# Edge rows picked in two levels in PSUM, and the attention product on ScalarE instead of GpSimd

**Trace summary.** One profiled execution on the slowest core, in us unless ns is written; L12 is line 12 of the kernel. 1 busy time (PEld: TensorE's weight loads), 2 busy tenths in 40 slices (PEclk: granted clock), 3 DMA queues, 4 the chain that ended last, 5 costly groups with the idle time before them and its releaser, 6 DMA issues. The chain is left out here.

```text
span 2921.2 us, 63066 instructions
## 1 busy us (share of the span) xinstructions
PE 2275.8 (78%) x25655; PEld 1795.6 (61%) x25655; DVE 2246.4 (77%) x4534; ACT 1286.9 (44%) x1812; POOL 437.6 (15%) x464
## 2 busy tenths in 40 slices
PE   2787899277885558796989898999938949996678
PEld 1455578266774334796989898899926624332555
DVE  3899999988877258469999999999953852666478
ACT  0343479266772002554655555565514321334233
POOL 0000000000004600541101001010044400100046
PEclk9999999588996678897999999999958965998589
DMA  2888920000003100331232323223230000000000
GB/s 79 253 279 281 294 73 1 0 1 1 1 1 114 24 0 1 95 132 58 100 115 96 112 97 112 94 103 120 79 111 7 1 1 0 0 0 0 0 9 29
DMA packets 78590, 209.87 MB, mean 72 GB/s; under 512 B 22598, under 2 KB 40390, under 8 KB 74696
## 3 DMA queue, kind: packets, MB, share of 16 engines
q1 hardware_dynamic: 70024, 180.27, 19.2%
q10 hardware_dynamic: 2304, 25.17, 2.1%
q0 software_dynamic: 6144, 3.03, 0.7%
HBM read 170.24 MB, written 38.14 MB: 71 GB/s over the span
## 5 line engine op out<-in xcount | busy, mean ns | idle before, releaser
L1695 PE MATMUL s_row_ps<-s_table,s_hot 128*128 128x96 bf16 x18432 | 821.8, 210 | 89.1 <-DVE s_hot L1780 67.2
L1695 PEld LDWEIGHTS s_row_ps<-s_table,s_hot 128*128 128x128 bf16 x18432 | 817.2, 100 | 93.7 <-issue 71.1
L272 PE MATMUL s_dist_ps<-s_gap,s_pick 128*128 128x256 f32 x2048 | 498.8, 396 | 20.2 <-ACT s_gap L288 20.2
L288 ACT ACTIVATE s_gap<-s_query,s_negkey 128x256 f32<-128x256 f32 x1024 | 429.7, 503 | 143.1 <-PE s_dist_ps L272 132.3
L272 PEld LDWEIGHTS s_dist_ps<-s_gap,s_pick 128*128 128x128 f32 x2048 | 387.9, 195 | 128.3 <-ACT s_gap L288 55.3
L1792 DVE COPY_PREDICATED s_got<-s_masks,s_row_ps 128x128 f32<-128x128 uint8 x1536 | 317.1, 302 | 69.9 <-PE s_row_ps L1695 68.6
L1750 ACT ACTIVATE s_hot<-s_square,ones 128x2048 bf16<-128x2048 bf16 x128 | 255.9, 1999 | 184.1 <-PE s_row_ps L1695 183.9
L1744 ACT ACTIVATE s_square<-s_code,s_minus_name 128x2048 bf16<-128x2048 f16 x128 | 256.0, 2000 | 100.4 <-DMA s_code<-code_row 86.2
L1731 POOL TENSOR_TENSOR s_product<-s_got,s_att 128x1024 f32<-128x1024 f32 x32 | 83.3, 2605 | 760.7 <-DVE s_hot L1780 720.0
L1780 DVE TENSOR_SCALAR s_hot<-s_code,s_code_name 128x2048 bf16<-128x2048 f16 x256 | 181.9, 759 | 5.6 <-DMA s_code<-code_row 5.6
L673 DVE SCALAR_TENSOR_TENSOR s_kept<-s_hi,s_half_p,s_row_ps 128x1024 f16<-128x1024 uint8 x128 | 163.3, 1276 | 0.0
(11 more groups left out here) (454 smaller groups left out, 3193.5 us busy)
## 6 DMA issues: line engine op xcount, KB each, us to landing
s_lo<-lo_row SPq DMA_DIRECT2D x128, 512.0 KB, 5.6
s_code<-code_row SPq DMA_DIRECT2D x128, 512.0 KB
slot_rows<-s_rows ACTq DMA_DIRECT2D x16, 1536.0 KB, 5.3
s_hi<-hi_row SPq DMA_DIRECT2D x256, 64.0 KB, 4.0
s_words_i<-in_tokens SPq DMA_DIRECT2D x1, 4096.0 KB, 11.8
start_rows<-s_got SPq DMA_DIRECT2D x4, 1024.0 KB, 7.7
s_dst_rows<-start_rows SPq DMA_DIRECT2D x1, 4096.0 KB, 12.5
s_x_t<-x_rows SPq DMA_DIRECT2D x1, 4096.0 KB, 13.8
```

The lines of the kernel that those rows point to most:

```text
L272: nc.tensor.matmul(self.dist_ps[row % 2][:, :], self.pick[:, HALF - 1 - u:3 * HALF - 1 - u], self.gap[:, n % self.AHEAD], start=False, sto ...
L288: self.nc.scalar.activation(self.gap[:, n % self.AHEAD], self.query[:, row // 4], ACT.Relu, bias=self.negkey[:, n:n + 1]).then_inc(self.ga ...
L1695: last = nc.tensor.matmul(row_ps[half][:, k, 0:SLOTS * GF], hot[:, half, m, k * P:(k + 1) * P], table[:, s, m].rearrange("p k f -> p (k f) ...
```

**Starting point.**

| | before |
|---|---|
| median of 3 runs | 2922.18 us |
| profiled execution | 2922.97 us, span 2921.2 us |
| mean granted TensorE clock | 0.869 of full speed |
| TensorE (matmul) busy | 2275.8 us, 78% |
| VectorE busy | 2246.4 us, 77% |
| ScalarE busy | 1286.9 us, 44% |
| GpSimd busy | 437.6 us, 15% |
| first to last matmul of the aggregation (`row_ps`) | 1205.1 to 2116.0 us |

**Computes.**

```python
h = (x_flat @ W_gat).reshape(M, HEADS, NUM_EXPERTS)          # 4 heads x 4 experts = 16 numbers a node
a_src = (h * att_src).sum(-1)
a_dst = (h * att_dst).sum(-1)
e = jax.nn.leaky_relu(a_src[src] + a_dst[dst], negative_slope=0.2)
e_max = jax.ops.segment_max(e, dst, num_segments=M)
ee = jnp.exp(e - e_max[dst])
denom = jax.ops.segment_sum(ee, dst, num_segments=M)
alpha = ee / (denom[dst] + 1e-16)
msg = h[src] * alpha[:, :, None]
agg = jax.ops.segment_sum(msg, dst, num_segments=M)
```

**Patch.**

`take` now works in two levels. One masked copy for each half, from PSUM to PSUM, lays the upper three candidate rows (48 numbers) over the lower three where the slot is 3 or more; then one plain copy and two masked copies of 16 numbers bring the right one of the three that are left to `got`. The masks change with it: mask 0 says "slot is 3 or more", masks 1 and 2 say "slot modulo 3 is 1 or 2". A group takes 8 copies instead of 12, with the same number of elements. The product moves from GpSimd to ScalarE: instead of two operations of 128x1024 a block there are 16 of 128x128, one for each of the 16 numbers of a row, with stride 16 in `got` and `product`, in two sets of eight within ScalarE's loop over the groups.

```diff
--- before.py
+++ after.py
@@ -503,6 +503,7 @@
 
 KINDS_HI = 2 + 2 * BATCH
 SPLITS, GROUPS, SLOTS = 3, 3, 6
+PICKS = SLOTS // 2
 CODE_BITS = 12
 CODE_MID = 1472.0
 GC = 16
@@ -1575,7 +1576,7 @@
         sb = ctx.sb
 
         code_i, code = sb("code_i", [P, COLS], I32), sb("code", [P, COLS])
-        slot_i, slot = sb("slot_i", [P, COLS], I32), sb("slot", [P, COLS])
+        slot_i, slot, upper = sb("slot_i", [P, COLS], I32), sb("slot", [P, COLS]), sb("upper", [P, COLS])
         code_t = sb("code_t", [P, COLS], F16)
         turn_ps = [ctx.ps(f"turn_ps{j}", [P, 4, P]) for j in range(4)]
         step, ready, turned, copied, sent = (ctx.sem(s) for s in ("step", "ready", "turned", "copied", "sent"))
@@ -1592,7 +1593,12 @@
                 v.tensor_copy(code[:, :], code_i[:, :]).then_inc(ready, 1)
                 done.add(v.tensor_copy(slot[:, :], slot_i[:, :]))
                 done.wait(dve)
-                for k in range(SLOTS):
+                done.add(v.tensor_scalar(upper[:, :], slot[:, :], float(PICKS), None, ALU.is_ge))
+                done.wait(dve)
+                v.tensor_copy(masks[:, 0], upper[:, :])
+                done.add(v.scalar_tensor_tensor(slot[:, :], upper[:, :], -float(PICKS), slot[:, :], ALU.mult, ALU.add))
+                done.wait(dve)
+                for k in range(1, PICKS):
                     v.tensor_scalar(masks[:, k], slot[:, :], float(k), None, ALU.is_equal)
 
             @block.tensor
@@ -1720,16 +1726,6 @@
                 for t in range(TILES):
                     nc.gpsimd.indirect_dma_start(start_rows, bass.IndirectOffsetOnAxis(ap=start_i[:, t:t + 1], axis=0),
                                                  heads[:, t], None, bounds_check=EDGES - 1, oob_is_err=False).then_inc(sent, 16)
-                pool.wait_ge(loaded, 16)
-                for b in range(EDGE_BLOCKS):
-                    pool.wait_ge(taken, 2 + (b + 1) * PER_BLOCK)
-                    if b:
-                        pool.wait_ge(step, b * STEPS_B - STEPS_B + 1)
-                    for j in range(2):
-                        part = slice(j * EB // 2, (j + 1) * EB // 2)
-                        pool.wait_ge(hot_ready, (GROUPS - 1) * min(edges_at(b) + j, COL_GROUPS))
-                        nc.gpsimd.tensor_tensor(product[:, part], got[:, b % RING, part], att[:, :].unsqueeze(1).to_broadcast([P, EB // 2, GF]),
-                                                ALU.mult).then_inc(multiplied, 1)
 
             @block.scalar
             def _(act):
@@ -1753,11 +1749,22 @@
                 apart(0)
                 apart(1)
                 together(0)
+                def weigh(b, first):
+                    act.wait_ge(taken, 2 + (b + 1) * PER_BLOCK)
+                    if b:
+                        act.wait_ge(step, b * STEPS_B - STEPS_B + 1)
+                    for f in range(first, first + GF // 2):
+                        nc.scalar.activation(product[:, :, f], got[:, b % RING, :, f], ACT.Copy, scale=att[:, f:f + 1]).then_inc(multiplied, 1)
+
+                act.wait_ge(loaded, 16)
                 for g in range(edges_at(EDGE_BLOCKS - 1) + PER_BLOCK + 1):
                     if g + 2 < COL_GROUPS:
                         apart(g + 2)
                     if g + 1 < COL_GROUPS:
                         together(g + 1)
+                    for b in range(EDGE_BLOCKS):
+                        if g in (edges_at(b) - 2, edges_at(b) - 1):
+                            weigh(b, (g - edges_at(b) + 2) * GF // 2)
                     for b in range(EDGE_BLOCKS):
                         if g == edges_at(b) + PER_BLOCK:
                             store(b)
@@ -1783,25 +1790,32 @@
                     b, at = g // PER_BLOCK, g % PER_BLOCK * GC
                     dve.wait_ge(looked_up, g + 1)
                     if b >= RING and at == 0:
-                        dve.wait_ge(multiplied, 2 * (b - RING + 1))
+                        dve.wait_ge(multiplied, GF * (b - RING + 1))
                     HC = GC // 2
-                    for k in range(SLOTS):
+                    for k in range(PICKS + 1):
                         for s in range(2):
                             if k:
-                                dve.wait_ge(slots_taken, g * 2 * (SLOTS - 1) + 2 * k - 1 + s)
-                            last = v.copy_predicated(got[:, b % RING, at + s * HC:at + (s + 1) * HC],
-                                                     masks[:, k, g * GC + s * HC:g * GC + (s + 1) * HC].unsqueeze(2).to_broadcast([P, HC, GF]),
-                                                     row_ps[g % 2][:, s * HC:(s + 1) * HC, k * GF:(k + 1) * GF])
-                            if k < SLOTS - 1:
+                                dve.wait_ge(slots_taken, g * 2 * PICKS + 2 * k - 1 + s)
+                            new = got[:, b % RING, at + s * HC:at + (s + 1) * HC]
+                            rows_of = row_ps[g % 2][:, s * HC:(s + 1) * HC]
+                            mask = masks[:, max(k - 1, 0), g * GC + s * HC:g * GC + (s + 1) * HC].unsqueeze(2)
+                            if k == 0:
+                                last = v.copy_predicated(rows_of[:, :, 0:PICKS * GF], mask.to_broadcast([P, HC, PICKS * GF]),
+                                                         rows_of[:, :, PICKS * GF:SLOTS * GF])
+                            elif k == 1:
+                                last = v.tensor_copy(new, rows_of[:, :, 0:GF])
+                            else:
+                                last = v.copy_predicated(new, mask.to_broadcast([P, HC, GF]), rows_of[:, :, (k - 1) * GF:k * GF])
+                            if k < PICKS:
                                 last.then_inc(slots_taken, 1)
-                    dve.wait_ge(slots_taken, (g + 1) * 2 * (SLOTS - 1))
+                    dve.wait_ge(slots_taken, (g + 1) * 2 * PICKS)
                     last.then_inc(taken, 1)
 
                 def edge_step(b, n, done):
                     half, cols = b % 2, slice(b * EB, (b + 1) * EB)
                     g = got[:, b % RING]
                     if n == 0:
-                        dve.wait_ge(multiplied, 2 * (b + 1))
+                        dve.wait_ge(multiplied, GF * (b + 1))
                         done.add(v.tensor_reduce(head[:, :, :], product[:, :, :].rearrange("p c (h e) -> p c h e", h=GH), AX.X, ALU.add))
                         if b:
                             done.add(v.tensor_copy(peak[:, half, :, 0:1], peak[:, 1 - half, :, EB:EB + 1]))
@@ -2485,7 +2499,7 @@
             no_edges = s.sb("no_edges", [P, TILES])
             has_none, last_rows = s.sb("has_none", [P, 1]), s.sb("last_rows", [P, OUT])
             not_first, minus_low = s.sb("not_first", [P, COLS], BF16), s.sb("minus_low", [P, COLS], BF16)
-            masks = s.sb("masks", [P, SLOTS, COLS], U8)
+            masks = s.sb("masks", [P, PICKS, COLS], U8)
             table = s.sb("table", [P, SPLITS, GROUPS, SLOTS, GF], BF16)
             proj, own_score = s.sb("proj", [P, TILES, GF]), s.sb("own_score", [P, TILES, GH])
             heads = s.sb("heads", [P, TILES, GH])
```

**Forecast.** VectorE was taken as the aggregation's limit from 1350 to 2116 us, with TensorE the limit after the change. Savings of 78 us there and 4 us in the tail sum to 82 us, giving 2840 us; likely range 2818 to 2870 us.

**Effect.** The kernel now needs 2.4% less time.

The kernel after took 2853.65 us (median of 4 runs, 2843.09 to 2859.83) against 2921.66 us before (median of 4 runs, three of them those of the first table): a ratio of 0.9761, 95% interval 0.973 to 0.9792. The profiled execution took 2843.09 us, span 2841.3 us, 79.9 us less than before.

What follows compares the result with a forecast made beforehand.

Steps and rivals of the forecast that it cites:

- The slowing of the scans: Aggregation, VectorE: five scans beside GpSimd's product take 4.17 us, alone 2.07; 2.1 us for each of 32 products, 67 us.
- ScalarE's product: Aggregation, ScalarE: 16 small operations a block, each under 0.38 us, together under 6 us, in the engine's idle time.
- The takes: Aggregation, VectorE: eight copies for twelve, same elements, save about 0.3 us a group, 30 us over the last 110 groups.
- penalty for a masked copy inside PSUM: In the takes: none expected for the new destination, as in-place work in PSUM runs at 1.04 ns an element.
- the way to 2950 us: Aggregation: half-rate masked PSUM copies and ScalarE's strided products delaying one-hot tiles cost 0.9 us a group; slower given 0.05.
- TensorE as the next limit: Aggregation: with some 95 us of VectorE work gone, TensorE becomes the limit; 78 us saved there.
- the floor of the matmuls: Aggregation from 1350 us, TensorE: 109 groups at 6.1 us are 666 us, against 766 before.
- heavy VectorE step: Aggregation, once each block: VectorE's reduce and scores still hold TensorE now and then, keeping the saving at 78 us.
- the tail: After the aggregation's matmuls: the last products slow six scans; moving them saves 4 us.

**Why the prediction was right, and where it missed.**

**The outcome and its main cause.** The prediction was 2840 us, within 2818 to 2870 us: 82 us off, because GpSimd's product no longer slows VectorE's scans and a take needs fewer copies, up to the point where TensorE becomes the limit. The kernel took 2853.65 us, 68.0 us less than the 2921.66 us before (ratio 0.9761, interval 0.973 to 0.9792). Taking the product off GpSimd is the cause: with that move alone, and the twelve copies a group left as they were, the kernel took 2851.91 us (ratio 0.974, interval 0.9719 to 0.9761), all of the gain. With a product on GpSimd that used tiles of its own and that nobody waited for, put beside the kernel after, it took 2904.7 us, 51 us more, and five scans beside it took 4.15 us instead of 2.03 us.

**The slowing of the scans: right, and nearly so in size.** The prediction gave VectorE 2.1 us back for each of 32 products, 67 us in all. With the product moved alone, VectorE's instructions on the scans' tile are busy 163.1 us instead of 225.9, 62.8 us less, and five scans where the product used to start take 2.03 us instead of 4.17. What the sum lacked is that VectorE's own waits shrink too. Before, TensorE was idle 3.75 us once in each of the earlier blocks, its granted clock then read 0.50, and VectorE waited some 2.4 us for it at a later take; such waits were 22.0 us from 1350 us on, and 8.7 us with the product moved alone. So that move alone shortened the aggregation by 71.6 us, more than the VectorE time it freed.

A scan here reads two tiles in SBUF. The Trainium skill, "SBUF — State Buffer", section "Who interferes with whom", says that a VectorE instruction with two SBUF inputs contends with a GpSimd instruction that reads SBUF, and that the ports they share are an exclusive lock. The trace agrees: the 2.1 us lost are about the length of one GpSimd operation (2.4 us). By the same section ScalarE has ports of its own, and here, too, the trace agrees: with ScalarE's product at 1886.95 to 1890.39 us, the scans at 1888.15 us take 2.03 us.

**The takes: each saving nearly right, its worth in the total wrong.** The prediction gave four copies fewer 0.3 us a group and 30 us in all. A take fell from about 2.35 to 2.11-2.14 us, so 0.21 to 0.24 us. With the two-level choice alone the aggregation ended its matmuls 23.4 us earlier and the kernel took 2911.88 us, 12.6 us less (ratio 0.9961, interval 0.9947 to 0.9976). On top of the product's move its share is 6 to 11 us within the aggregation, since TensorE is then mostly the limit, and none that can be seen in the total: 2853.65 us with both parts against 2851.91 us with the product's move alone, and on another chip 2854.53 against 2845.1 us, with ratios to the kernel before whose intervals overlap (0.9743 to 0.9771 and 0.9722 to 0.9756). No penalty for a masked copy inside PSUM was forecast, and there is none: 384 elements took 0.555 us, against 0.298 us for 128 from PSUM to SBUF, 1.0 ns for each further element. So the half rate there that the way to 2950 us needed did not come.

**TensorE as the next limit: right.** The prediction counted 666 us as the floor of the matmuls from 1350 us on, and 78 us saved of 766 there; the last matmul came 84.7 us earlier, which leaves 681 us. TensorE was busy 506 of 525 us and then 156.6 of 160, and waited 18.7 us in eleven pieces for VectorE's one-hot tiles, as the prediction expected now and then behind a heavy VectorE step. With a third of the matmuls left out, this stretch shrank by only 25 us of 696 and TensorE waited 162 us: both engines are near their limit. One reading of the prediction was wrong: it counted 5,290 matmuls from 1875 to 2116 us and called a few records missing. The trace has 5,185 there and all 18,432 in the whole loop, so 36.0 groups at 6.7 us each, not 36.7 at 6.6. The floor stands even so: after the change 3,684 matmuls were busy 156.6 us, 6.1 us a group.

**ScalarE's product: under-sized, but harmless.** The prediction said under 0.38 us an operation and under 6 us a block, in idle time. Eight took 3.44 us, 0.43 us each, 6.9 us a block and 109 us in all. Whether the stride of 64 bytes makes them slow was not tried. While the loop runs nobody waits for them, and from 1350 us on TensorE waits for none of ScalarE's one-hot tiles. At the end VectorE does wait; the six scans before, then the end after:

```profile
2118.67 6.54 DVE L1842 TENSOR_TENSOR_SCAN s_rows<-s_weight,s_rows,s_got 128x128 f32<-128x128 f32 x6
...
2033.71 2.41 DVE L1856 TENSOR_TENSOR_SCAN s_rows<-s_weight,s_rows,s_got 128x128 f32<-128x128 f32 x6
2035.98 1.64 DVE L1856 TENSOR_TENSOR_SCAN s_rows<-s_weight,s_rows 128x128 f32<-128x128 f32 x4
2040.48 2.29 DVE L1819 TENSOR_REDUCE s_head<-s_product 128x512 f32<-128x2048 f32 x1 [2.86 <-ACT s_product L1757]
```

The six scans fell from 6.54 to 2.41 us, the 4 us that the prediction put on the tail (what follows the last matmul of the aggregation), but VectorE then waits 2.86 us for the last product. The tail shrank by 1.7 us, so this term was too large.

**The missing term: the second attention's clock.** The prediction stopped at the aggregation's end. Its own part came out above the sum (86.4 us at the last scan, against 82), and 8.2 us were given back in the second attention: its score matmuls took 190.6 us instead of 182.4 us in the profiles, as the clock rose 30 us after the first of them instead of 13 us. In a second profile of the kernel after it was 48 us, and 197.7 us. The profiled run, at 2843.09 us, is 3 us above the prediction; that is partly luck, since the aggregation's extra 4 us and the 8.2 us of the attention offset each other. How much of the 14 us between 2840 and the median is this clock isn't known. The mean granted clock of the four runs points the same way (0.875 in the run of 2843.09 us, 0.867 in that of 2859.83 us), but does not say in which stage. What decides the moment stays open, and so does whether the two-level choice is worth keeping on top of the product's move.

**What to carry to other kernels.**

An engine that is busy 15% of the time can still cost time on another: look for instructions of the limiting engine that take longer beside it, by comparing the same instruction with and without the neighbour at work, and multiply the excess by the number of times. Such work may be worth moving even where it takes more time: here 109 us on ScalarE, beside which the scans kept their 2.03 us, for 83 us on GpSimd. Once the first gain makes another engine the limit, a second saving on the old one is worth a fraction of its size (here 6 to 11 us of the 23.5 us that it brought alone); measure the parts alone and together before keeping both.

**What the hardware showed that was not expected.**

The granted clock at the start of the second attention rose from 0.5 to 1.0 about 13, 30 or 48 us after the first score matmul, although TensorE was busy without a pause from about the fifteenth microsecond on where it rose late, and the score matmuls took about 182.4, 190.7 or 197.7 us with it. The same kernel showed two of these in two profiles. A difference of under 10 us between variants is hidden by it until the length of that stage is taken out. In the aggregation of the kernel before, the clock also fell to 0.50 behind TensorE's pauses of 3.75 us, and stayed at 1.00 behind those of 1.4 to 1.7 us.

The Trainium skill, "TensorE: Matmul & The Clock Gate", Part 1, says that the clock has two levels and that activity releases the lower one. Both levels appear in this trace (0.50 and 1.00, 1.2 and 2.4 GHz); but busy alone did not settle the moment: in a second profile of the kernel after, TensorE was busy 20 of 20 us from 2422 to 2442 us and the clock stayed at 0.50.
